# Handing on by half of the heads, by chunk and by tile in a two-layer block, with the turns of two sequences laid anew

### Which function is being tuned?

```python
# x: (16, 256, 128) float32
xn = _layernorm(x)
x = x + _L0_attn_ref(xn, ...) + _L0_ffn_ref(xn, ...)    # L0_ffn_ref: two layers, below
xn = _layernorm(x)
x = x + _L1_attn_ref(xn, ...) + _L1_ffn_ref(xn, ...)    # dense, compressed, top-64 attention; 8 experts, top 2

def _layer(x, wqkv, qs, ksc, wo, lg, lb, w1, b1, w2, b2):   # twice, HEADS 8, DIM_HEAD 64, WINDOW 64
    h = shift_token(x)
    qkv = h @ wqkv
    q, k, v = jnp.split(qkv, 3, axis=-1)
    ...
    q = l2norm(q) * qs
    k = l2norm(k) * ksc
    q, k = rotary_xpos(q, k)
    o = local_attention(q, k, v)
    o = o.transpose(0, 2, 1, 3).reshape(b, n, INNER)
    x = x + o @ wo
    h = shift_token(x)
    mu = h.mean(-1, keepdims=True)
    var = h.var(-1, keepdims=True)
    h = (h - mu) / jnp.sqrt(var + 1e-05) * lg + lb
    h = h @ w1 + b1
    a, g = jnp.split(h, 2, axis=-1)
    h = a * jax.nn.gelu(g, approximate=False)
    x = x + h @ w2 + b2
    return x
```

### What does the change do?

In both layers the stages from the projection of queries and keys to the mean work on one PSUM bank (half of the heads of a tile) where they worked on two, with a semaphore step for each: squares, sums, scaling of tile 1, cosine part of tile 1, turns, copies, maxima, exponentials, products with the values. The products of queries with keys (sim) still run by tile. The output projection is done tile by tile. The three gelus and the three gated products each signal, the third chunk first, and the down product takes each as it comes. The addition of epsilon to the variance is folded into the root's bias and one of Newton's steps. The strings of TURNS are written anew for all four engines.

```diff
@@ -49,9 +49,11 @@
 
     return [(name, l, t) for name, t in (
         ("qk", 0), ("norm", 0), ("qk", 1), ("unit", 0), ("norm", 1), ("rot", 0), ("v", 0), ("unit", 1),
-        ("v", 1), ("rot", 1), ("turn", 0), ("sim", 0), ("turn", 1), ("exp", 0),  ("sim", 1),
-        ("exp", 1), ("turn_p", 0), ("pv", 0), ("turn_p", 1), ("mean", 0), ("pv", 1), ("turn_o", 0), ("mean", 1), ("turn_o", 1),
-        ("wo", 0), ("ln", 0),
+        ("v", 1), ("rot", 1), ("turn", 0), ("turn", 1), ("sim", 0), ("max", 0), ("max", 1), ("turn", 2), ("turn", 3),
+        ("exp", 0), ("exp", 1), ("sim", 1), ("max", 2), ("max", 3), ("turn_p", 0), ("turn_p", 1), ("exp", 2), ("exp", 3),
+        ("pv", 0), ("pv", 1), ("mean", 0), ("mean", 1), ("turn_p", 2), ("turn_p", 3), ("turn_o", 0),
+        ("pv", 2), ("pv", 3), ("mean", 2), ("mean", 3), ("turn_o", 1),
+        ("wo", 0), ("wo", 1), ("ln", 0),
         ("ln_out", 0), ("gate", 0), ("product", 0), ("down", 0))]
 
 
@@ -83,10 +85,10 @@
            "m": (0, MIXTURE), "n": (1, MIXTURE), "w": (0, SPLITS)}
 
 TURNS = {
-    "PE": "aaaaaaaaabbbeaaaaaaaabbaabbbbbbaabbaaaaaaaffababaabbaffbbaabbaaaaaabbbbbgbbaagbababbaabggaabbaabbbbbbaaaaabbaabbabbabbaaabbabbabbbbpbpmmmmmbmmbmmmbbbmmmmbmbmmmqmmqnnnnmmmnnnnnnnmnnnnmmmnmmmnnnmnnnnmppppppppppppnnnnqqqqqqqqqqqqmmnnnppppnqqqqpqnnnpqmnabeemnwwwwwwwwwwwwwwww",
+    "PE": "aaaaabbaaaaeaabaaaaaaaaaaaaaaabbaaaabbbbaaaaaaabbaaaaabbbfafbabbbbaaabbbbbbbabbbbbbbffbbbbaabbbbbaaaaaagaabagabaaababbggaaaaaaabaaaaaaabbabbbbaaabbaaaaabbbabbbbbabbbaaabbbbabbbbbbbbbbababbbbbpbpmmmmmmmbmbmmbbbmmmmbmbmqqmmnnnnnmnnnnnmnnnnmmmnnnnnmnnnnmmppppppppppppnnnnmmmmmnnnnqqqqqqqqqqqqmppppnpqqqqmmnnpqmqnabeemnwwwwwwwwwwwwwwww",
...
@@ -276,12 +278,20 @@
 
         SPLIT_X = [("hn", 0), ("h", 1), ("hn", 1), ("y", 0)]
 
-        MLP_PRODUCTS = ("x1T", "h2_tokens", "hnT", "gates", "hidden", "x2T")
-        MLP_SUMS = ("h2", "hn", "gated", "x2")
+        MLP_PRODUCTS = ("x1T", "h2_tokens", "hnT", "gates", "third", "hidden", "x2T")
+        MLP_SUMS = ("h2", "hn", "gated2", "gated0", "gated1", "x2")
 
         def unit(l, t):
 
             return TILES * l + t + 1
+
+        def half(l, t, h):
+
+            return 2 * (TILES * l + t) + h + 1
+
+        def scaled(l, t, h):
+
+            return 3 * l + (2 + h if t else 1)
 
         def product(l, what):
             return len(MLP_PRODUCTS) * l + MLP_PRODUCTS.index(what) + 1
...
@@ -490,9 +501,10 @@
                     act.wait_ge(g["qT0_done"], s + 1)
                     nc.scalar.copy(q0T[:, s, :], bank[:, 1, 0:S]).then_inc(g["qT0_ready"], 1)
                 if name == "qk":
-                    act.wait_ge(gs["qk_done"][s], unit(a, t))
-                    nc.scalar.activation(bufA[:, j].rearrange("p (a h) n -> p a (h n)", a=2),
-                                         bank[:, 2 * t:2 * t + 2, :], ACT.Square).then_inc(gs["qk_sq"][s], 1)
+                    for h in range(2):
+                        act.wait_ge(gs["qk_done"][s], half(a, t, h))
+                        nc.scalar.activation(bufA[:, j, HEADS * h:HEADS * (h + 1)].rearrange("p h n -> p (h n)"),
+                                             bank[:, 2 * t + h, :], ACT.Square).then_inc(gs["qk_sq"][s], 1)
                     if t == 0:
                         nc.scalar.copy(bufB[:, j, 0:HEADS].rearrange("p h n -> p (h n)"), bank[:, 2 * t, :]).then_inc(gs["qc_ready"][s], 1)
                 if name == "norm":
@@ -503,30 +515,33 @@
                     by_heads = bank[:, t, :].rearrange("p (h n) -> p h n", n=DIM_HEAD)
                     nc.scalar.copy(v[:, s, t, :, 0:DIM_HEAD], by_heads).then_inc(gs["v_ready"][s], 1)
                 if name == "turn":
-                    act.wait_ge(gs["qkT_done"][s], unit(a, t))
-                    nc.scalar.copy(qkT[:, s, :, tok(t)], bank[:, 2 * t:2 * t + 2, :].rearrange("p a (b n) -> p (a b) n", n=P)
+                    i, h = divmod(t, 2)
+                    act.wait_ge(gs["qkT_done"][s], half(a, i, h))
+                    nc.scalar.copy(qkT[:, s, 4 * h:4 * h + 4, tok(i)], bank[:, 2 * i + h, :].rearrange("p (b n) -> p b n", n=P)
                                    ).then_inc(gs["qkT_ready"][s], 1)
                 if name == "exp":
-                    act.wait_ge(gs["max_ready"][s], unit(a, t))
-                    if t == 1:
-                        last = nc.scalar.activation(bufB[:, j], bufA[:, j], ACT.Exp, scale=8.0)
+                    i, h = divmod(t, 2)
+                    j, rows = TILES * s + i, slice(HEADS * h, HEADS * (h + 1))
+                    act.wait_ge(gs["max_ready"][s], half(a, i, h))
+                    if i == 1:
+                        last = nc.scalar.activation(bufB[:, j, rows], bufA[:, j, rows], ACT.Exp, scale=8.0)
                     else:
-                        for h in range(HEADS):
-                            head = h // 4 + 2 * (h % 4)
+                        for k in range(4):
                             last = nc.scalar.activation(
-                                bufB[:, j].rearrange("p a b -> p (a b)")[:, h * P:(h + 1) * P],
-                                bank[:, 2 * t + h // 4, P * (h % 4):P * (h % 4) + P], ACT.Exp,
-                                scale=q_factor[:, j, head:head + 1],
-                                bias=ssq[:, j, 8 + h:9 + h])
+                                bufB[:, j, rows].rearrange("p a b -> p (a b)")[:, k * P:(k + 1) * P],
+                                bank[:, 2 * i + h, P * k:P * k + P], ACT.Exp,
+                                scale=q_factor[:, j, 2 * k + h:2 * k + h + 1],
+                                bias=ssq[:, j, 8 + 4 * h + k:9 + 4 * h + k])
                     last.then_inc(gs["p_ready"][s], 1)
                 if name == "turn_p":
-                    act.wait_ge(gs["pT_done"][s], unit(a, t))
-                    nc.scalar.copy(bufC[:, j].rearrange("p (a h) n -> p a (h n)", a=2), bank[:, 2 * t:2 * t + 2, :]
+                    i, h = divmod(t, 2)
+                    act.wait_ge(gs["pT_done"][s], half(a, i, h))
+                    nc.scalar.copy(bufC[:, TILES * s + i, HEADS * h:HEADS * (h + 1)].rearrange("p h n -> p (h n)"), bank[:, 2 * i + h, :]
                                    ).then_inc(gs["pT_ready"][s], 1)
                 if name == "turn_o":
                     act.wait_ge(gs["oT_done"][s], unit(a, t))
                     nc.scalar.copy(oT[:, s, :, tok(t)], bank[:, 2 * t, :].rearrange("p (b n) -> p b n", n=P)).then_inc(gs["oT_ready"][s], 1)
-                if name == "wo":
+                if name == "wo" and t == 1:
                     act.wait_ge(gs["mlp_product"][s], product(a, "x1T"))
...
@@ -548,10 +563,10 @@
                     act.wait_ge(gs["mlp_product"][s], product(a, "gates"))
                     for c, (o, n) in enumerate(CH):
                         if c == 2:
-                            act.wait_ge(gs["mlp_product"][s], product(a, "hidden"))
+                            act.wait_ge(gs["mlp_product"][s], product(a, "third"))
                         src = bank[0:n, 3, c * S:(c + 1) * S] if c < 2 else bank[0:n, 1, 0:S]
-                        last = nc.scalar.activation(ge[0:n, s, c, :], src, ACT.Gelu, bias=b1g[0:n, a, c:c + 1])
-                    last.then_inc(gs["gelu_ready"][s], 1)
+                        nc.scalar.activation(ge[0:n, s, c, :], src, ACT.Gelu, bias=b1g[0:n, a, c:c + 1]
+                                             ).then_inc(gs["gelu_ready"][s], 1)
                     nc.scalar.preload_act_table_set(LN_EXP)
                 if name == "down" and a < DEPTH - 1:
                     act.wait_ge(gs["mlp_product"][s], product(a, "x2T"))
...
+            def newton(y, x, t, eps=None):
 
                 link(nc.vector.scalar_tensor_tensor(t, y, -0.5, y, ALU.mult, ALU.mult))
-                link(vt(t, t, x, ALU.mult))
+                link(vt(t, t, x, ALU.mult) if eps is None else nc.vector.scalar_tensor_tensor(t, x, eps, t, ALU.add, ALU.mult))
...
                 for j in js:
                     last = after_wait(nc.vector.bn_aggr, meanvar[:, j, :], stats[:, j, :])
-                link(last)
-                r = slice(js[0], js[-1] + 1)
-                nc.vector.tensor_scalar(vareps[:, r], meanvar[:, r, 1], 1e-5, None, ALU.add).then_inc(gs["var_ready"][s], 1)
+                last.then_inc(gs["var_ready"][s], 1)
 
             def normalise(s, k, src, dst, ready):
                 dve.wait_ge(gs["rstd_ready"][s], k + 1)
                 r = slice(TILES * s, TILES * (s + 1))
-                link(newton(rstd[:, r], vareps[:, r], newt[:, r, 0]))
+                dve.wait_ge(gs["var_ready"][s], k + 1)
+                link(newton(rstd[:, r], meanvar[:, r, 1], newt[:, r, 0], 1e-5))
                 for t in tiles:
                     j = TILES * s + t
...
@@ -678,15 +693,9 @@
             def cos_part(l, s, t, part):
 
                 j = TILES * s + t
-                if t == 1:
```

(161 more changed lines are left out.)

39 lines of the change are left out of this document (19 added, 20 removed).

### Where does the old version spend its time?

How to read it: one execution, slowest core, us unless ns; L and a number is a source line. 1 busy time by engine, 2 the same in 40 slices (tenths; PEclk the granted TensorE clock), 3 DMA queues, 4 the chain that set the end, 5 groups by cost and what they waited for, 6 DMA issues and landing times.

```text
span 207.8 us, 4183 instructions; the slowest of 8 cores (203.1 to 207.8 us)
## 1 busy us (share of the span) xinstructions
PE 180.2 (87%) x1544; PEld 148.8 (72%) x1544; DVE 142.3 (68%) x439; ACT 121.0 (58%) x277; POOL 64.6 (31%) x74
## 2 busy tenths in 40 slices
PE   0397679997799998799998878898999999999994
PEld 0133456594587767678776666777999999999994
DVE  2278983776657885667885475669589999937522
ACT  2235754654667864677853795448654573586840
POOL 0275534260190324100518395101021007650000
PEclk9999996799999999999999999999999999999999
DMA  6999980020007302000020002800000000000001
GB/s 93 279 314 323 355 285 25 0 54 0 0 0 271 136 3 51 0 3 0 2 54 0 5 0 50 353 3 2 0 5 0 0 3 2 3 0 0 3 0 50
DMA packets 5394, 14.19 MB, mean 68 GB/s; under 512 B 461, under 2 KB 3327, under 8 KB 4991
## 3 DMA queue, kind: packets, MB, share of 16 engines
q1 hardware_dynamic: 4511, 7.66, 12.6%
q0 software_dynamic: 576, 5.68, 7.7%
q10 hardware_dynamic: 288, 0.59, 1.0%
HBM read 12.60 MB, written 0.26 MB: 62 GB/s over the span
## 4 chain that ended last, share of the span: by engine, by line
PE 71%; ACT 12%; DVE 10%; issue 3%; DMA 2%; POOL 0%; DVEq 0%; ACTq 0%
PE ps L909 59%; PE ps L916 6%; PE ps L912 5%; DVE ge L796 2%; DMA x<-x 2%; ACT qkT L507 2%; ACT bufB L516 1%; ACT ge L553 1%; DVE bufB L627 1%; ACT bufA L494 1%; DVE stats L654 1%; ACT bufB L512 1%; ACT bufC L524 1%; DVE xn L668 1%; DVE hT L784 1%
## 5 line engine op out<-in xcount | busy, mean ns | idle before, releaser
L380 POOL TENSOR_TENSOR bufA<-bufB,tab_sin 128x512 f32<-128x512 f32 x16 | 24.7, 1552 | 48.5 <-DVE bufB L627 24.7
L587 ACT ACTIVATE qkT<-ps,small 128x256 f32<-128x256 f32 x64 | 25.7, 473 | 9.4 <-PE ps L909 9.3
L909 PE MATMUL ps<-m_w,qkT 128*128 128x128 f32 x256 | 30.9, 276 | 0.0
L909 PEld LDWEIGHTS ps<-m_w,qkT 128*128 128x128 f32 x256 | 29.7, 192 | 0.2
L909 PE MATMUL ps<-x_hi,m_w_hi 128*128 128x256 f32 x64 | 20.2, 316 | 0.0
L909 PE MATMUL ps<-wqkv,hT 128*128 128x512 f32 x24 | 16.2, 824 | 2.6 <-ACT xT L477 2.6
L909 PE MATMUL ps<-x_hi,m_w_lo 128*128 128x256 f32 x64 | 17.9, 280 | 0.0
L909 PE MATMUL ps<-x_lo,m_w_hi 128*128 128x256 f32 x64 | 17.9, 280 | 0.0
L858 DVE SCALAR_TENSOR_TENSOR fast<-ps,comb,fast 128x128 f32<-128x128 f32 x32 | 9.6, 344 | 10.7 <-PE ps L909 10.5
L912 PE MATMUL ps<-ident,bufB 128*128 128x128 f32 x104 | 15.8, 287 | 1.3 <-DVE bufB L627 1.3
L909 PEld LDWEIGHTS ps<-qkT 64*128 64x128 f32 (+1 forms) x256 | 12.5, 166 | 5.4 <-issue 3.4
(11 more groups left out here) (201 smaller groups left out, 422.8 us busy)
## 6 DMA issues: line engine op xcount, KB each, us to landing
m_w_hi<-in_m_w POOLq DMA_DIRECT2D x1, 2048.0 KB, 17.9
m_w<-in_m_w SPq DMA_DIRECT2D x1, 2048.0 KB, 8.2
m_w<-in_m_w POOLq DMA_DIRECT2D x1, 2048.0 KB, 9.6
vmix<-v SPq DMA_DIRECT2D x8, 130.0 KB, 2.3
m_w<-in_wqkv SPq DMA_DIRECT2D x1, 768.0 KB, 14.7
wqkv_hi<-in_wqkv POOLq DMA_DIRECT2D x1, 768.0 KB, 12.0
m_w<-in_w SPq DMA_DIRECT2D x1, 684.0 KB, 13.1
w_hi<-in_w POOLq DMA_DIRECT2D x1, 684.0 KB, 10.7
```

The lines of the kernel that those rows point to most:

```text
L380: return nc.gpsimd.tensor_tensor(bufA[:, j, hs].rearrange("p h (a n) -> p h a n", a=2), halves[:, :, ::-1], tab, ALU.mult)
L587: last = nc.scalar.activation(hbuf[:, s, a % 2, 2 * t + i, :], bank[:, 1 - t, S * i:S * (i + 1)], ACT.Relu, bias=m_b1[:, a, 2 * t + i:2 * ...
L909: return nc.tensor.matmul(out, a, b, start=start, stop=stop, skip_group_check=shared)
```

### How fast was the old version?

| | us |
|---|---|
| median of 3 runs | 208.84 (207.97 to 209.22) |
| the profiled execution, its own time | 209.91 |
| its span on the slowest core (core 2) | 207.8 |
| spans of all cores | 203.1 to 207.8 |
| TensorE busy in the span | 180.2 (87%) |
| VectorE busy | 142.3 (68%) |
| ScalarE busy | 121.0 (58%) |
| GpSimd busy | 64.6 (31%) |

### Faster or slower?

The kernel now needs 5.2% less time.

| | before | after |
|---|---|---|
| median, us | 209.03 (4 runs) | 197.98 (4 runs, 196.66 to 198.93) |
| ratio, 95% interval | | 0.9477 (0.9412 to 0.9542) |
| span of a core at full clock in the profile | 203.1 (core 5) | 194.1 (core 6) |
| TensorE idle from 9 us to the last down product, on that core | 16.4 | 7.6 |

The account below looks back on a forecast made before the run. Up to about 150 us a chain between engines bounds the kernel, and TensorE's idle time (8 us in the stretches read) the gain. Terms gave 4 x (0.5 + 1.0 + 0.8) = 9 us at most, 4 counted: 208.8 - 4 = 204.8, range 201.3 to 208.6.

Parts of the forecast that it names:

- little more: TensorE idle time between the stretches read, up to about 150 us; said to add little to their 8 us.
- the output projection by tile: Behind the last turn, 2.01 us of matmuls becomes about 1.0, once per layer and sequence, four times.
- the gated chunks: Feed-forward part: chunks handed on one by one, so 1.27 us becomes about 0.45, four times.
- one copy: The qkT copy works on one bank instead of two: 1.02 us becomes about 0.5, four times.
- hazard: New turns put an instruction behind the other sequence's late half; with VectorE limiting and clock dip about 211 us.
- fear of a busier VectorE: VectorE, busy 20.2 of 25 us in the second layer, becomes the layers' limit through its extra instructions.
- The fixed cost of halved instructions: Halved instructions add a fixed cost to VectorE, busy 20.2 of 25 us in the second layer; cost not sized.
- a dip spared: If the denser order spares the slowest core its clock dip, up to 3 us more is won.

### Why was the prediction wrong: the gain is in the fit of turns and handing on, and I sized neither?

**Main cause.** TensorE's idle time from 9 us to the end of the two layers fell from 16.4 to 7.6 us at the same busy time (118.9 and 118.7 us), and this needs both sides of the change, the finer handing on and the new turns. Medians of the four combinations:

| us | handing on as before | handing on by half, chunk and tile |
|---|---|---|
| turns of before | 209.0 | 207.2 |
| turns of after | 218.6 | 198.0 |

The finer handing on is worth 2 us under the old turns and 20.6 under the new ones; the new turns cost 9.6 us with the coarse handing on and win 9.2 with the fine one. The traces show where, for the first layer of one sequence: turns and products of the other sequence now stand behind the output projection and around the layer norm, where TensorE had stood still for 2.4 us. Nothing stands between the hidden and the down products any more, and the chunk by chunk handing on keeps the wait there at 0.90 us (2.06 with the three chunks waiting for each other). That the shorter latencies are what lets the layout do so is my reading of these rows.

**The bound: half of what was there.** The prediction took the idle time of TensorE as the limit of the gain, which held: 9.0 us between cores at full clock were won out of 16.4 idle on the core before. But it summed 8 us of idle time from stretches of 74 us, and called what lies between them "little more". The stretches left out held as much again, 2.9 + 2.6 + 2.7 = 8.2 us (length, then busy us of TensorE), on core 2 before:

```profile
40.00:60.00 20.00, 17.14 (x172) 13.44 (x172) 12.56 (x39) 11.99 (x25) 7.40 (x7) 1.00 0.06 14
110.00:125.00 15.00, 12.36 (x123) 9.75 (x122) 7.91 (x18) 10.25 (x21) 10.93 (x10) 1.00 0.01 2
125.00:150.00 25.00, 22.35 (x197) 18.93 (x196) 17.34 (x73) 14.53 (x32) 4.11 (x6) 1.00 0.22 85
```

This alone did not break the sum: with 16.4 us as the bound, half of the 9 us that its terms add up to would still be 4.6. That 8.8 of the 16.4 us were won, about the half that the prediction put on its own amounts, is luck: of its terms only the projection's kept to a half.

**The step that broke the sum: its terms, one right and two far too small.** For the output projection by tile the prediction counted 4 x 1.0 us, half of it won, so 2 us; with that part alone put back the time rose by 1.9 us. For the gated chunks it counted 4 x 0.8 us, half of it won, so 1.6 us; with them alone waiting for each other again it rose by 7.5 us, as TensorE's waits for them went from 2.0 to 6.6 us and the clock fell more often. For the halves it counted one copy (qkT, 0.5 us four times, so 1 us won), though squares, sums, maxima, exponentials, turned probabilities and means hand on by half too. With the new turns, the chunks and the projection by tile kept, but both banks handed on at once and epsilon not folded in, the kernel took 212.5 us, 14.5 more than after.

**The turns as a side matter: wrong, and behind the two small terms.** The sum has no term for the new turns. The prediction named them only as a hazard, an instruction held up behind a late half of the other sequence, at 211 us together with a busier VectorE and a clock dip. Such waits show under the new turns with nothing finer: 218.6 us, with 5.8 us for the gated chunks and 4.3 for qkT. In the change itself these are 2.0 and 2.6 us. Pricing the finer handing on in the old order, as the sum did in substance, gives what that order yields: with the old turns and all of the finer handing on the kernel took 207.2 us, with TensorE idle for 16.2 us. What was saved at qkT and at the gated chunks came back as waits for the mean (1.4 to 4.4 us) and for hT (1.8 to 2.9). In part VectorE is the reason there: three times it took 3.07 us for two halves of the cosine part beside GpSimd, where before it took 1.22 us for both in one instruction, and its busy time in the layers was 107.6 us against 97.7. So the prediction's fear of a busier VectorE came true under the old turns, and not under the new ones (99.1 us).

**The fixed cost of halved instructions: right, and small.** The maximum over a tile's scores took 1,220 ns for 1,024 elements and 683 ns for 512, so two halves cost 146 ns more; the sum of squares, which is read from SBUF, went from 1,213 to 2 x 679 ns, 145 more, and ScalarE's copy of qkT from 1,012 to 2 x 586 ns, 160 more. In all VectorE's busy time in the layers rose by 1.4 us. The Trainium skill, page "VectorE: DVE Perf Modes", section "The TRN2 errata", says that SBUF latency is exposed between instructions, so that many small tiles pay it each, and advises tiles of 512 elements or more. The sum of squares agrees, and the two that read PSUM cost as much; the halves are just 512 elements, and under the new turns the earlier hand-on outweighed it.

**The clock: not the cause.** The prediction allowed up to 3 us for a dip spared. The core spans at a granted clock of 0.998 or more have medians of 204.1 us before (44 of them, from eleven runs) and 194.6 after (20, from four), 9.5 us apart; the slowest core of a run was 206.8 and 196.1 us on average. So about 9.5 us are won at full clock, and 1.2 us are the slowest core losing less to the clock (2.7 and 1.5 us).

What stays open: which single move in the turns matters most was not tried, since the four engines' strings were only exchanged whole. Nor is it known how much of the old turns' poor yield is VectorE's slow cosine part beside GpSimd. The 9.6 us that the new turns cost with the coarse handing on hold for one way of joining two half steps, at the place of the second.

### What carries over to other kernels?

When interleaved strands run in a fixed order, finer hand-ons and a new order have to be priced as one: take the idle time of the limiting engine over the whole stretch as what can be won, and look at which waits the old order leaves without filler. Here the finer hand-on alone moved waits to the next such places, and the order laid for short latencies was slower than before when all of them were long again. Whoever tries only one half of such a change and sees little should not drop the other.

### What was not expected of the hardware?

**The clock takes more than the wait.** With the three gated chunks waiting for each other, the median core span grew by 5.7 us over after and the slowest core of a run by 7.7 us on average, and every core in every run lost some clock; with only the output projection put back, TensorE waited 2.0 us for those chunks and 21 of 32 core spans stayed at 0.998 or more. On one core a wait of 2.06 us stood in a stretch of five microseconds with 2.94 us of TensorE busy; the engine was at work again when the granted clock fell, and from 57 to 62 us it was 0.50, which is 1.2 of 2.4 GHz. Another core of the same execution had the same wait and the same 2.94 us, and its clock stayed at 1.00 there. The Trainium skill, page "TensorE: Matmul & The Clock Gate", section "The HAM clock gate", says that how busy the array has been lately sets its clock and that there are just these two levels. The 0.50 behind the sparse stretch agrees; that the second core kept its clock shows that the same wait need not cost it.

**VectorE and GpSimd side by side.** Two instructions of VectorE over 512 elements each took 3.07 us together while GpSimd worked on the same tile (2.96 us for its two), where one of the same size took 0.69 us with GpSimd idle. One VectorE instruction over all 1,024 elements took 1.22 us in the same place of the kernel before, and there GpSimd's two took 3.54 us. What makes the difference was not tried.
